# Experts in pairs with half tiles side by side, sixteen pairs of weights loaded ahead, and the shared expert's products moved

## The chip, the core and the metric

The kernel runs on one core of a Trainium2 chip. The metric is the device time of one execution in microseconds, lower is better.

## What is computed

A gated cross-attention block followed by a mixture of experts, all in fp32: 8 batches of 128 tokens, 256 channels. The attention works over the 256 channels as its positions, with 16 heads of 8 rows each. Then every token goes to 6 of 64 experts and to a shared one.

```python
x = x + tanh(g_xattn) * attention(layernorm(x), ctx, mask, Wq, bq, Wk, bk, Wv, bv)      # 16 heads, head size 8
h = layernorm(x)
probs = softmax(h @ gate_w.T)                            # 1024 tokens x 64 experts
topk_w, topk_idx = top_k(probs, 6); topk_w /= sum(topk_w)
routed = sum over the 6 chosen e: topk_w * (silu(h @ w1[e].T) @ w2[e].T)   # w1: 64 x 176 x 256, w2: 64 x 256 x 176
shared = (silu(g) * u) @ shared_down.T                   # g, u: 1024 x 352 each, from h @ shared_gate_up.T
out = x + tanh(g_ffn) * (routed + shared)
```

## The kernel before

All engines have their own hand-written program; semaphores order them. SyncE (SP) issues most loads, each engine's instructions run in the order written, and SP's DMA queue serves its transfers in that order too.

**Attention.** A list of steps `a` sets the order. Step `a` below 128 computes the scores of one head of batch `a // 16` (L1173), of which VectorE takes the maxima (L935); from step 24 on every second step recomputes the scores of a pair of heads with the maximum folded in (L1195), ScalarE takes the exponential (L751), and every fourth step multiplies with the values (L1211), where four heads of 32 columns each stand side by side. The dictionary `events` puts other work between them: `max`, `out`, `back` (the output back to tokens), `tokens` (transposes for the router, L1242), `router` (L1247) and `place` (L1157: the slot of each token at each of its experts). The scores and events use three banks in turn (`RING`). The operands of the scores are laid in `q_st` and `k_st`, three buffers of each, through HBM: projections (L1095), their split into a high and a low part (`full`, `high`, `low`), `send_parts`, and `load_stacks` three batches ahead. For each batch but the last, GpSimd normalizes the tokens (L607), makes the one-hot rows of the chosen experts (`ranks`, L346 to L353) and scatters each token with its six expert numbers into `slots` in HBM, 1024 places of 1072 bytes an expert (`dispatch`, six scatters, L588). ScalarE's queue writes blanks to the first 128 places of every expert beforehand, 16 transfers at steps 6, 10, ... 66 (L718); `place(0)` on VectorE waits for all.

**Shared expert.** `shared_up(j)`, j = 0 to 5, makes three column groups for each half of the batches (8 passes of 512 columns), tanh on ScalarE (L711) and two products on VectorE (L877, L878) follow. Steps 132, 141 and 150 hold j = 0, 1, 2; the others stand behind attention. `shared_down(b)` (L1147, 6 passes of 256 columns) makes batch b's product and VectorE adds it to `x_sb` (L882). All eight stand ahead of the experts.

**Experts.** 66 tiles of up to 128 tokens: one for each expert and two for experts with more (`OVER`; a loop for still more stands at the end). PE's order for a tile is the transposes of tile n+3's rows (L1293), the second product of tile n (L1312, two matmuls over 88 rows each, 256 columns) and the first product of tile n+2 (L1303, four matmuls with 88 columns of weights, 128 tokens). ScalarE copies the transposed rows (L763), makes tanh (L770) and copies the product out (L776, `take_y`) to one of four buffers `y_sb`. VectorE finishes silu (L1044) and works out where each row goes (L1024 to L1029), GpSimd scatters the rows to `routed` (L621). SP loads `w_sb2`, 8 slots, an expert's weights in two transfers (96 partitions of 3456 bytes, 32 of 1408), and four buffers of `rows`. The first eight experts' weights are loaded from `b_done` 56 on, that is after seven of eight batches' pairs.

**End.** SP loads `routed` back as `y6` (8 transfers), VectorE weights and adds the six products of five batches to `x_sb` (L1070), ScalarE weights those of batches 1, 3 and 5 and PE adds them, with `x_sb` as the seventh, through the identity (L1345). The output is stored a batch at a time.

## Time and profile before

| what | value |
|---|---|
| median of 3 runs | 413.7 us (405.61 to 414.1) |
| the profiled execution, its own time | 408.86 us |
| its span | 407.1 us |
| mean granted TensorE clock | 0.939 of full |
| busy: PE, VectorE, ScalarE, GpSimd | 337.2, 236.3, 176.3, 197.4 us |
| HBM read, written | 54.07 MB, 30.65 MB |

The profiled execution's own time stands beside its span: 1.8 us lie before the first and after the last recorded instruction. Busy time is the sum over an engine's instructions; a chain of waits is followed back from the last instruction. GB/s and the DMA's share are over the core's 16 DMA engines.

### The profile page before, as it was taken

The page shows a single profiled execution, that of the slowest core. Times are in us where ns is not written, and L with a number is a line of the kernel's source. Part 1 is how long each engine was busy: PE and PEld are TensorE (multiplying, and loading weights), DVE is VectorE, ACT ScalarE, POOL GpSimd, SP SyncE. Part 2 cuts the span into 40 slices and gives each one's busy share as a digit, 9 for nine tenths or more (in the row PEclk, how much of TensorE's full clock was granted, in tenths as well). Part 3 has the DMA queues.
Part 4 walks back from the last instruction along what each step waited for, and adds up shares of the span by engine and source line. Part 5 has one row for each costly group of instructions (what it writes and reads, how often), then busy time and mean ns, then how long its engine had stood idle before and what let it go on. Part 6 is the DMA issues. An engine that isn't in the chain of part 4 may idle for free.

```text
span 407.1 us, 7992 instructions
## 1 busy us (share of the span) xinstructions
PE 337.2 (83%) x2211; PEld 243.4 (60%) x2211; DVE 236.3 (58%) x654; ACT 176.3 (43%) x349; POOL 197.4 (48%) x260
## 2 busy tenths in 40 slices
PE   3069697989999999897587799999999999899065
PEld 1047464565655655454333689888878888788053
DVE  5899775878788785334456344434434443344175
ACT  5002275656566566661001045555545454455052
POOL 8947101153868778587863124444434444343200
...
GB/s 164 253 276 326 314 336 317 166 217 123 135 148 54 185 12 82 131 252 68 27 94 108 29 157 274 273 287 291 280 283 281 282 272 269 258 255 137 149 420 167
DMA packets 47757, 83.00 MB, mean 204 GB/s; under 512 B 8567, under 2 KB 35168, under 8 KB 46696
## 3 DMA queue, kind: packets, MB, share of 16 engines
...
q14 instruction: 15, 0.12, 0.1%
HBM read 54.07 MB, written 30.65 MB: 208 GB/s over the span
## 4 chain that ended last, share of the span: by engine, by line
PE 43%; DMA 21%; DVE 20%; issue 5%; SPq 5%; POOL 3%; ACT 1%; DVEq 1%; ACTq 0%; POOLq 0%
DMA rows<-slots 12%; PE score L1303 8%; DVE mx L935 6%; PE b L1173 5%; PE b L1211 5%; PE score L1195 5%; PE score L1312 4%; PE b L1312 4%; DMA y<-routed 3%; DMA q_st<-q_parts 3%; PE b L1135 3%; PE b L1293 3%; DVE xn L833 2%; DVE x_sb L1070 1%; PE score L1135 1%
## 5 line engine op out<-in xcount | busy, mean ns | idle before, releaser
L621 POOL DMA_INDIRECT routed<-y_sb,s_idx x66 | 64.1, 971 | 87.3 <-ACT y_sb L776 66.1
L935 DVE TENSOR_REDUCE mx<-b 128x2 f32<-128x512 f32 x128 | 83.1, 684 | 17.8 <-PE b L1173 17.8
L751 ACT ACTIVATE probs<-score 128x1024 f32<-128x1024 f32 x64 | 65.3, 1025 | 53.9 <-PE score L1195 53.5
L1173 PE MATMUL b<-k_st,q_st 126*128 126x256 f32 x256 | 61.0, 340 | 15.8 <-DMA q_st<-q_parts 11.2
L1044 DVE SCALAR_TENSOR_TENSOR hs<-th,score 88x256 f32<-88x256 f32 x66 | 27.5, 417 | 72.7 <-ACT th L770 70.2
L1303 PE MATMUL score<-xe,w_sb 128*88 128x128 f32 x528 | 68.7, 273 | 1.2 <-ACT xe L763 1.2
L1303 PEld LDWEIGHTS score<-xe,w_sb 128*88 128x88 f32 x528 | 63.8, 156 | 7.2 <-issue 1.6
L1173 PEld LDWEIGHTS b<-k_st,q_st 126*128 126x128 f32 x256 | 41.8, 203 | 37.2 <-DVE mx L935 17.6
L588 POOL DMA_INDIRECT slots<-xn,slot_u x48 | 47.9, 997 | 25.8 <-issue 13.7
L1195 PE MATMUL score<-q_st,k_st 128*128 128x512 f32 x128 | 43.1, 421 | 4.3 <-DMA q_st<-nm 4.3
L770 ACT ACTIVATE th<-score 88x256 f32<-88x256 f32 x66 | 25.1, 380 | 30.8 <-PE score L1303 30.7
L1312 PE MATMUL score<-w_sb,hs 88*128 88x256 f32 x132 | 34.6, 384 | 0.6 <-issue 0.2
L1211 PE MATMUL b<-probs,v_pad 128*32 128x256 f32 x512 | 34.3, 385 | 0.0
L1312 PE MATMUL b<-w_sb,hs 88*128 88x256 f32 x132 | 34.1, 380 | 0.1
L763 ACT ACTIVATE xe<-b 128x256 f32<-128x256 f32 x66 | 25.0, 379 | 18.5 <-PE b L1293 17.7
L1293 PE MATMUL b<-ident,rows 128*128 128x128 f32 x132 | 27.3, 289 | 5.0 <-DMA rows<-slots 3.8
L1312 PEld LDWEIGHTS score<-w_sb,hs 88*128 88x128 f32 x132 | 22.4, 190 | 3.7 <-issue 1.7
L1195 PEld LDWEIGHTS score<-q_st,k_st 128*128 128x128 f32 x128 | 20.8, 198 | 5.9 <-DMA q_st<-nm 4.7
L1312 PEld LDWEIGHTS b<-w_sb,hs 88*128 88x128 f32 x132 | 22.4, 190 | 2.2 <-DVE hs L1044 0.5
L1211 PEld LDWEIGHTS b<-probs,v_pad 128*32 128x32 f32 x512 | 13.3, 109 | 17.0 <-issue 8.2
L577 POOL TENSOR_SCALAR v_pad<-vals,mask_c 128x128 f32<-128x128 f32 x16 | 9.6, 615 | 27.1 <-PE b L1211 27.0
L1345 PE MATMUL b<-y,ident 128*128 128x256 f32 x36 | 10.6, 455 | 13.5 <-ACT y L805 13.5
...
## 6 DMA issues: line engine op xcount, KB each, us to landing
...
slots<-prod ACTq DMA_DIRECT2D x16, 536.0 KB, 5.8
...
```

The lines of the kernel that those rows point to most:

```text
L588: pool.indirect_dma_start(out=slots, out_offset=bass.IndirectOffsetOnAxis(ap=slot_u[:, b, k:k + 1], axis=0), in_=xn[:, b, :], in_offset=No ...
L621: pool.indirect_dma_start(out=routed, out_offset=bass.IndirectOffsetOnAxis(ap=s_idx[:, e.r:e.r + 1], axis=0), in_=y_sb[:, e.r % 4, :], in_ ...
L751: act.activation(probs[:, p % 4, 0:1024], score[p % 2][:, :], ACT.Exp, scale=1.0 / ROOT).then_inc(exp_done, 1)
L770: act.activation(th[:, e.r % 2, :], bank[3 + e.r % 2][0:IC, 0:2 * P], ACT.Tanh, scale=0.5).then_inc(th_done, 1)
L935: dve.tensor_reduce(mx[:, b % 2, :, h % 2 * HP + h // 2], bank[a_bank[a]].rearrange("p (c s) -> p c s", c=TC), AX.X, ALU.max).then_inc(max ...
L1044: dve.scalar_tensor_tensor(hs[:, e.r % 2, :, :].rearrange("p c n -> p (c n)"), th[:, e.r % 2, :], 1.0, bank[3 + e.r % 2][0:IC, 0:2 * P], A ...
L1173: last = mm(bank[a_bank[a]][:, c * T:(c + 1) * T], q_st[b % 3][0:AROWS, h % 2 * HP + h // 2, c * P:(c + 1) * P], k_st[b % 3][0:AROWS, h // ...
L1195: last = mm(score[p % 2][:, c * 2 * T:(c + 1) * 2 * T].rearrange("p (u t) -> p u t", u=2), k_st[b % 3][:, h // 2, c * P:(c + 1) * P], head ...
L1211: last = mm(bank[6][32 * i:32 * i + 32, 0:T], v_pad[:, b % 2, c, 4 * g + i, :], pr[:, i % 2, c, :], start=(c == 0), stop=(c == TC - 1))
L1293: last = tr(bank[7 * (e.r % 2)][:, k * P:(k + 1) * P], rows[:, e.r % 4, k * P:(k + 1) * P], ident[:, :])
L1303: last = mm(bank[3 + e.r % 2][0:IC, c * P:(c + 1) * P], w1_sb[:, e.r % WR, k, c * IC:(c + 1) * IC], xe[:, e.r % 2, k, :], start=(k == 0), ...
L1312: last = mm(bank[5 + e.r % 2][:, 0:T], hs[:, e.r % 2, c, :], w2_sb[0:IC, e.r % WR, c, :], start=(c == 0), stop=(c == 1))
```

## The change

- **Experts in pairs.** One step now does two experts (`PAIRS` = 33). The 176 inner columns are cut in 128 and 48 (padded to 64) instead of 88 and 88. The first product has four matmuls of 128 columns of weights and four of 64 columns, the two experts' tails at PSUM partitions 0 and 64 of one range. The second product takes the two experts' 48-row tails at partitions 0 and 64 first, into two banks, and then their 128-row parts. tanh and silu's product run once a pair, over 384 columns with 128 partitions; the rows' copy once, over 512. `y_sb` keeps four buffers, that is two pairs, and there are now four banks for y. PE's order in a step is transposes of pair n+2, first product of n+1, second of n.
- **Weights.** A pair's weights lie as one row of 5888 bytes a partition (112 partitions), and 4864 bytes for the last 16. `w_sb2` has 16 slots of pairs and lies over attention's buffers. SP loads pairs 0 to 3 when the parts are sent, and 4 to 7, 8 to 11, 12 to 15 as the pairs of heads of batches 5, 6 and 7 are done; in the loop pair n+15 follows when pair n-1's second product is done. Rows are loaded as pairs, four ahead, and stand before the weights in a step.
- **Shared expert.** No `shared_up` is left in attention: up(0) stands behind `back` of batch 7, up(1) behind its `router`, the others behind the counts. The eight products down move behind the experts, five for VectorE to add, three (batches 1, 3, 5) kept in PSUM with `x_sb` added, to which the weighted rows are added later. The factor of tanh(g_ffn) moves into `s_h`.
- **Attention's events.** Projections j = 2 to 7 become events at steps 5, 7, 20, 22, 34, 36, with the three banks in turn; `place` and others move by some steps; `ranks` of batches 5 and 6 move from GpSimd to VectorE; blanks are written at steps 10, 14, ... 70; the 19 small instructions of `g_off` and `lim` become three, and the values of `taken` that GpSimd waits for are later ones.

```diff
+        for j, a in ((2, 5), (3, 7), (4, 20), (5, 22), (6, 34), (7, 36)):
+            events.setdefault(a, []).append(("proj", j, 0))
...
+            back, tokens, router, place = ((51, 57, 61, 69) if b < RANKS_ON_POOL else (51, 57, 60, 66) if b < B - 2 else
+                                           (51, 58, 60, 70) if b == B - 2 else (49, 53, 56, None))
...
-        blanks_at = {6 + 4 * n: n for n in range(E // 4)}
-
-        up_at = {NA + 4 + 9 * j: j for j in range(SC)}
-        DOWNS = STEPS - 8
+        blanks_at = {10 + 4 * n: n for n in range(E // 4)}
+
+        up_after = {("back", B - 1, 0): 0, ("router", B - 1, 0): 1}
...
+                    both = w_pair[bass.ds(e.v, 1)].rearrange("o p n -> p (o n)")
+                    sp.dma_start(w_sb2[0:ROWS_T, slot, :], both[0:ROWS_T]).then_inc(w_in[slot], 16)
+                    sp.dma_start(w_sb2[ROWS_T:P, slot, 0:2 * WE], both[ROWS_T:P, 0:2 * WE]).then_inc(w_in[slot], 16)
...
-            sp.wait_ge(b_done, NP - 8)
-            for e in range(WR):
-                load_weights(Ex(0, e))
-            sp.wait_ge(b_done, NP)
+            for j in range(4, B):
+                sp.wait_ge(parts_out[j], PARTS_OUT[j % 2])
+            for n in range(4):
+                if n:
+                    sp.wait_ge(b_done, NP - 8 * (3 - n))
+                for e in range(4 * n, 4 * n + 4):
+                    load_weights(Pair(e))
...
             def take_y(e):
-                act.wait_ge(s2, e.v + 1)
-                if not first(e, 4):
-                    act.wait_ge(y_out[e.r % 4], 16 * e.use(4))
-                act.activation(y_sb[:, e.r % 4, :], bank[5 + e.r % 2][:, 0:T], ACT.Copy).then_inc(y_done, 1)
+                for i in range(2):
+                    act.wait_ge(s2, e.tile(i) + 1)
+                    if not first(e, 2):
+                        act.wait_ge(y_out[y_ring(e, i)], 16 * e.use(2))
+                    act.activation(y_sb[:, y_ring(e, i), :], y_bank(e, i), ACT.Copy).then_inc(y_done, 1)
...
-            experts(act, [(0, take_y), (L_S1, tanh), (L_X, take_x)])
+            experts(act, [(L_X, take_x), (L_S1, tanh), (0, take_y)])
...
+                h = bank[3 + e.r % 2]
+                for i in range(2):
                     for k in range(TC):
+                        mm(h[:, i * P:(i + 1) * P], w_inner(slot, i, k), xe[:, e.r % 2, i * TC + k, :],
+                           start=(k == 0), stop=(k == TC - 1))
+                for k in range(TC):
+                    for i in range(2):
+                        last = mm(h[64 * i:64 * i + 64, 2 * P:3 * P], w_inner(slot, i, k, True), xe[:, e.r % 2, i * TC + k, :],
+                                  start=(k == 0), stop=(k == TC - 1))
...
+                for i in range(2):
+                    mm(y_bank(e, i), hs[64 * i:64 * i + TAIL, e.r % 2, 2 * P:3 * P], w_outer(slot, i, True),
+                       start=True, stop=False)
+                for i in range(2):
+                    mm(y_bank(e, i), hs[:, e.r % 2, i * P:(i + 1) * P], w_outer(slot, i),
+                       start=False, stop=True).then_inc(s2, 1)
```

On PE, an expert tile in the loop before (`rows_in` is the landing of rows, `xe_done` ScalarE's copy of them transposed, `hs_done` the hidden values, `y_done` the product's copy):

```order
L1293 MATMUL b<-ident,rows 128x128 [waits xe_done,rows_in0]
L1293 MATMUL b<-ident,rows 128x128
L1312 MATMUL score<-w_sb,hs 128x256 [waits y_done,hs_done]
L1312 MATMUL score<-w_sb,hs 128x256
L1303 MATMUL score<-xe,w_sb 88x128 [waits hs_done,xe_done,w_in4]
L1303 MATMUL score<-xe,w_sb 88x128 x3
```

A step of the loop now, two tiles (L1312 are the transposes, L1324 and L1328 the first product's full parts and tails, L1342 and L1345 the second product's tails and full parts):

```order
L1312 MATMUL b<-ident,rows 128x128 [waits xe_done,rows_in0]
L1312 MATMUL b<-ident,rows 128x128 x3
L1324 MATMUL score<-xe,w_sb 128x128 [waits hs_done,xe_done,w_in15]
L1324 MATMUL score<-xe,w_sb 128x128 x3
L1328 MATMUL score<-xe,w_sb 64x128 x4
L1342 MATMUL score<-w_sb,hs 128x256 [waits y_done,hs_done]
L1342 MATMUL b<-w_sb,hs 128x256
L1345 MATMUL score<-w_sb,hs 128x256
L1345 MATMUL b<-w_sb,hs 128x256
```

The second product stands last in the step, and each product has a group of half tiles and a group of full ones.

On PE between the counts of tokens and the experts, before (L1135 is `shared_up`, L1271 to L1277 make the plan of extra tiles, L1147 is `shared_down`; six such products follow in all):

```order
L1135 MATMUL score<-ctx_sb,sgu_sb 128x512 [waits xt_done,ld_shared]
L1135 MATMUL score<-ctx_sb,sgu_sb 128x512 x3
L1271 MATMUL score<-extra,tri_f 64x1 [waits beg_in]
L1135 MATMUL score<-ctx_sb,sgu_sb 96x512 [waits sh_done,xt_done,ld_shared]
L1135 MATMUL score<-ctx_sb,sgu_sb 96x512
L1135 MATMUL b<-ctx_sb,sgu_sb 96x512 x2
L1275 MATMUL score<-t_in,iota_p 1x47 [waits plan_in]
L1276 MATMUL score<-t_c,ones_f 1x47
L1277 MATMUL score<-extra,ones_f 1x1
L1147 MATMUL b<-sd_sb,s_h 128x256 [waits acc_done,plan_done,sh_done]
L1147 MATMUL b<-sd_sb,s_h 128x256 x2
L1147 MATMUL score<-sd_sb,s_h 128x256 [waits sh_done]
```

The same place now (L1164 is `shared_up`, L1286 to L1292 the plan, L1312 the first transposes of expert rows):

```order
L1286 MATMUL score<-extra,tri_f 64x1 [waits beg_in]
L1164 MATMUL score<-ctx_sb,sgu_sb 128x512 [waits sh_done,xt_done]
L1164 MATMUL score<-ctx_sb,sgu_sb 128x512 x3
L1290 MATMUL score<-t_in,iota_p 1x47 [waits plan_in]
L1291 MATMUL score<-t_c,ones_f 1x47
L1292 MATMUL score<-extra,ones_f 1x1
L1164 MATMUL score<-ctx_sb,sgu_sb 96x512 [waits sh_done,xt_done]
L1164 MATMUL score<-ctx_sb,sgu_sb 96x512
L1164 MATMUL b<-ctx_sb,sgu_sb 96x512 x2
L1312 MATMUL b<-ident,rows 128x128 [waits rows_in0,sh_done,lim_done]
```

No product down is left there, and one more `shared_up` is (two more stand ahead of these rows, ahead of `tokens` of batch 7 and behind its `router`).

On SP, where the weights loaded ahead end and the rows begin, before (`s2` is the second product's end, `xpose` the transposes', `idx` the rows' goals):

```order
L439 DMA w_sb<-in_w_a 96x864
L440 DMA w_sb<-in_w_b 32x352
L456 DMA rows<-slots 128x268 [waits dispatched,b_done]
L456 DMA rows<-slots 128x268 x3
L456 DMA rows<-slots 128x268 [waits idx,xpose] x3
L439 DMA w_sb<-in_w_a 96x864 [waits s2]
L440 DMA w_sb<-in_w_b 32x352
L456 DMA rows<-slots 128x268 [waits idx,xpose]
```

And now (112x1472 and 16x1216 are a pair's weights):

```order
L464 DMA w_sb<-in_w_pair 112x1472
L465 DMA w_sb<-in_w_pair 16x1216
L478 DMA rows<-slots 128x2x268 [waits dispatched]
L478 DMA rows<-slots 128x2x268 x3
L478 DMA rows<-slots 128x2x268 [waits idx,xpose] x2
L464 DMA w_sb<-in_w_pair 112x1472 [waits s2]
L465 DMA w_sb<-in_w_pair 16x1216
L478 DMA rows<-slots 128x2x268 [waits idx,xpose]
```

Sixteen pairs instead of eight tiles stand ahead of the rows, and in the loop rows stand ahead of the weights.

## Rows read from the trace of the kernel before

**Rows 1.** The page's first line.
```profile
span 407.1 us, 7992 instructions
```

**Rows 2.** Chain of waits, attention: start us, us, engine and line.
```profile
103.84 0.66 PE b L1232 x4
...
155.78 0.66 PE b L1232 x4
...
162.99 3.43 PE b L1135 x8
...
173.37 3.44 PE b L1135 x8
...
181.16 0.93 PE score L1195 x4
```

**Rows 3.** Chain of waits, from attention to the experts.
```profile
193.45 2.90 POOL mask_bc L348 x6
...
201.87 3.52 PE score L1135 x4
205.39 2.64 PE b L1135 x4
...
230.56 1.31 PE score L1147 x6
...
232.43 0.45 PE b L1293 x2
```

**Rows 4.** Chain of waits, experts.
```profile
241.43 0.88 PE score L1303 x8
242.30 0.22 PE b L1293 x2
242.52 0.86 PE b L1312 x4
243.39 0.88 PE score L1303 x8
...
258.19 6.99 DMA rows<-slots
...
374.44 0.24 ACT y_sb L776
```

**Rows 5.** Chain of waits, the end.
```profile
379.46 2.09 DMA routed<-y_sb,s_idx
...
385.05 13.57 DMA y<-routed
```

**Rows 6.** Windows: PE, PEld, DVE, ACT, POOL, PEclk, DMA share, GB/s.
```profile
200.00:216.00 16.00, 13.78 (x46) 6.34 (x44) 10.33 (x42) 1.41 (x4) 10.26 (x11) 0.68 0.22 81
...
386.00:398.00 12.00, 7.57 (x25) 6.28 (x26) 8.73 (x18) 6.62 (x17) 0.00 (x0) 0.63 1.02 418
240.00:370.00 130.00, 125.00 (x835) 108.36 (x834) 55.27 (x237) 65.58 (x179) 57.61 (x60) 1.00 1.04 274
```

**Rows 7.** DMA issues: KB each, median us from issue to landing.
```profile
slots<-prod ACTq DMA_DIRECT2D x16, 536.0 KB, 5.8
...
routed<-y_sb,s_idx POOLq DMA_INDIRECT x66, 6.9
```

**Rows 8.** Timeline, last blanks issued and the first placing.
```profile
91.19 0.38 ACTq L718 DMA_DIRECT2D slots<-prod  x1
...
97.44 0.54 DVE L888 TENSOR_TENSOR prod<-mask_bc,b 128x384 f32<-128x384 f32 x1
```

**Rows 9.** Groups by line: busy us, mean ns, idle before, releaser.
```profile
L751 ACT ACTIVATE probs<-score 128x1024 f32<-128x1024 f32 x64 | 65.3, 1025 | 53.9 <-PE score L1195 53.5
...
L588 POOL DMA_INDIRECT slots<-xn,slot_u x48 | 47.9, 997 | 25.8 <-issue 13.7
...
L763 ACT ACTIVATE xe<-b 128x256 f32<-128x256 f32 x66 | 25.0, 379 | 18.5 <-PE b L1293 17.7
```

**Rows 10.** Chain of waits, one group of products with the values.
```profile
166.87 1.00 PE b L1211 x16
```

463 lines of the change are left out of this document (241 added, 222 removed).

## The prediction

> **What bounds the kernel now.** I read the page first, then the chain of waits in order of time, then the stages with the windows view, then the groups by line and the DMA issues. The span is 407.1 us; the execution that was profiled took 408.9, so 1.8 us lie around the span [rows 1]. All sums below are made against 408.9. The median of the three runs shown is 413.7 and their lowest 405.6, so the profiled execution sits in the lower half of its own spread, and my number does too.
>
> The chain of waits cuts the span into four stages. Up to the last pair of heads at 181.2 runs attention, one batch in (155.78 - 103.84)/3 = 17.3 us [rows 2]. From there to 232.4, where the first transposes of expert rows start, the chain goes through the router of the last batches, the placing of tokens and the shared expert: 51.3 us in which PE works, GpSimd places and both wait for each other [rows 2, 3]. From 232.4 to the last copy of an expert's product at 374.4 are the experts, 142.0 us for 66 tiles, 2.15 us a tile [rows 3, 4]. The rest, 32.7 us of span, is the scatter's landing, the load of y6 and the last sums [rows 5].
>
> In the experts two limits stand close together. A tile whose inputs are there costs PE 0.22 for the transposes, 0.88 for L1303 and 0.86 for L1312: 1.96 us, and the rows at 241.43 and 243.39 are that far apart. The missing 0.19 a tile is the DMA's: the chain goes over a 6.99 us load of rows several times, and from 240 to 370 the engines of the DMA are never free (share 1.04, 274 GB/s) [rows 4, 6]. So taking work from PE alone would gain little here; the bytes have to leave the stage too, and this change does both.
>
> **Term 1, attention to the last pair of heads.** Two of the shared expert's six steps up (`shared_up`) leave attention: 3.43 and 3.44 us, both on the chain, the second just as the first [rows 2]. That is -6.9. The projections of four double batches move from a crowd at the start into the batches, the same matmuls in other banks; their parts are now sent later, ahead of the reload of the third batch's stacks on SP's queue, and the preloads of weights share the DMA with the last loads of maxima. I put +1.5 for these, between -1 and +5. The writes of blanks move four steps (step: 17.3/16 = 1.08 us) back, and `place(0)`, which waits for all of them on VectorE, one step forward. Now the last is issued at 91.2 and `place(0)` runs at 97.4; then it is issued at 95.5 and wanted at 96.4, and a blank takes 3.4 to 5.8 us to land (5.8 is the median issue; 97.4 - 91.2 bounds the last one at 6.2 now) [rows 7, 8]. VectorE, with the maxima behind it and PE behind those, stands for 2.5 to 5 us, less what the three banks hide: +2.6, bounds 0 and +5. Term 1: -2.8, bounds -8 and +3.
>
> **Term 2, from the last pair to the experts.** I walk along PE's order. With the step up gone that stood between `place(5)` and `tokens(6)`, and with the one-hot rows (`ranks`) of batches 5 and 6 on VectorE (six comparisons take 2.90 us on GpSimd, on the chain [rows 3]), `back(7)` comes 9.2 us after the last pair where it came 11.2 after. Then up(0) 3.5, tokens(7), place(6), to 15.7; router(7) and up(1), under which VectorE makes the ranks of batch 7, to 20.0; place(7) and the counts 2.9, to 22.9; four more steps up at 3.5 and the small plan products 0.4: 37.3. Before it was 51.3: what is gone is mainly the eight products down (4 x 1.30 in one piece at the end, with four waits among them, ahead of 232.4 [rows 3]) and up(3), which cost 3.52 + 2.64 = 6.2 instead of 3.5: PE had stood behind GpSimd's comparisons, and the clock of 200 to 216 is 0.68, a mean of its two levels of 1.2 and 2.4 GHz [rows 3, 6]. Next late is GpSimd: a dispatch is six scatters at (47.9 + 13.7)/48 = 1.28 us [rows 9]. Two in a row from 15.7 end at 31.1; 2.1 for their landing and 2.1 for the first rows (the price of the scatter at 379.46 for both [rows 5]) make 35.3, 2 us ahead of PE. Term 2: -14.0. Bounds: -18 if one of the steps up hides in waits, -6 if two or three steps up fall on the low clock (2.7 each) or the preload's 16 x 0.737 = 12 MB delay the dispatch.
>
> **Term 3, the experts.** PE's work for a pair of tiles: transposes 4 x 0.11 = 0.44; the full parts of the first product 4 x 0.22 = 0.87, the two tails of 64 columns, if they share the array, 2 x 0.22 = 0.43; the tails of the second product, 48 rows at partitions 0 and 64, 0.43 if they share it, and its full parts 0.86. That is 3.03 against 3.92 for two tiles. That column groups share the array is in the trace: 16 passes of L1211, each 256 columns, took 1.00 us, and four such passes of L1312 take 0.86 one after another, so 16 alone would take 3.4 [rows 4, 10]. That row groups do is shown by no row; 0.43 if not. A change of grouping costs something: the 16 passes in four rounds should last 0.86 and last 1.00, so 0.14 is lost around them. Three changes a pair at 0.1 make a step of 3.3 us.
> The Trainium skill, "TensorEngine Tiling (Array Packing)", section Key Properties, states that a change of tiling mode drains TensorE, which speaks against mixing full and half tiles in each pair. The trace agrees, with the 0.14 us above as the size; at that price three times the sum would grow by 33 x 0.12 = 4 us.
>
> The DMA per pair: weights (2 x 128 x 608 + 112 x 256) x 4 bytes = 0.737 MB, rows 2 x 128 x 1072 bytes = 0.274, the scatter 2 x 128 x 1024 = 0.262. Sixteen pairs are loaded ahead, so 17 of 33 pairs are loaded within the loop. Rows and scatter at today's 274 GB/s: 1.96 us. The weights' price is unknown, as lines of 5888 bytes stand in no row: at 274 GB/s 2.69 us, at the 418 GB/s of y6's lines of 6144 bytes 1.76 [rows 6]. I take 2.24, between them, since the length is y6's but the 112 and 16 partitions are uneven as today's 96 and 32. A pair with weights: 4.2 us (3.7 to 4.65), a pair without 1.96. SP's queue is in order, so the rows of pair n+4 lie behind the weights of pair n+14. They are asked for three steps ahead, 9.9 us, of which 5.2 are a landing under load (2.1, 0.95 and one pair's weights); 4.7 us of backlog pass before PE waits. So the first 17 steps last 17 x 4.2 - 4.7 = 66.7, the 16 later ones 16 x 3.3 = 52.8, the filling 2.5: 122.0 against 142.0. Term 3: -20.0, bounds -30.6 (PE alone: 33 x 3.3 + 2.5 = 111.4) and -10 (weights at 274 GB/s, row groups not shared).
> ScalarE and VectorE don't bound it: a copy of 256 columns costs 0.38 and one of 1024 costs 1.03 [rows 9], so the four of a pair (512, 384, 256, 256 columns) cost 1.9 of 3.3 us. But the wait added there is close: y_sb keeps four buffers, now two pairs, and `take_y` of pair n+2 waits for the landing of pair n's scatters, with the copy of the next pair's rows and tanh queued behind it on ScalarE, and PE behind those. Two steps must hold the landing, 6.9 us, one more issue on GpSimd, 1.28, and 0.3 of copy and signals: 8.5, or 4.2 a step, no more than the DMA's own pace. The landing is the median of today [rows 7].
>
> **Term 4, the end.** The products down (8 x 1.3 = 10.4 us, twice that at 1.2 GHz) run while the scatters land and y6 comes in, from 374 to 398.6 in the rows; their cover is the 13.57 us of y6 and the 6 us ahead of it [rows 5]. Without that cover they would cost 4 to 10. I put +0.5 for the second scatter of the last pair; bounds -1 and +5.
>
> **The sum.** 408.9 - 2.8 - 14.0 - 20.0 + 0.5 = 372.6 us.
>
> **The rivals.**
> A. The preload and longer lines take the DMA out altogether and PE sets all 33 steps. For it: 418 GB/s in y6, and less to load in the second half. Against: 274 GB/s over 130 us, with uneven partitions. 142.0 - 111.4 = 30.6 instead of 20.0: 362.0.
> B. The half tiles don't run side by side, so the change doesn't do what it says. For it: no row shows row groups. Against: [rows 10]. The step is 3.03 + 0.43 + 0.43 + 0.3 = 4.2 in all 33: 138.6 + 2.5 = 141.1, a gain of 0.9; the time is 391.7.
> C. The middle doesn't shrink: preloads, dispatch and low clock eat the 14.0. For it: the clock of 0.68 [rows 6]. Against: PE now has work at each wait. 386.6.
> D. Slower: the scatter's landing, longer than now, sets the pace of all pairs through y_sb's ring. Its place is `take_y` on ScalarE. At a landing of 8.7 us a step is (8.7 + 1.6)/2 = 5.15, the stage 170 + 2.5 = 172.5 instead of 142.0, the time 408.9 - 2.8 - 14.0 + 30.5 + 0.5 = 423.1. It makes the kernel slower by over 2% from a landing of about 8.3 us on. For it: landings of 6.9 at the median with the DMA full [rows 7]. Against: the last one takes 2.1 us, once the loads are over [rows 5], as in the second half of the new loop.
> The Trainium skill, "DMA: Bandwidth & Descriptors", section Queues, rings and completion order, says that each DMA engine turns round-robin between the queues that have work, a packet at a time; by that a scatter would wait for few packets of SP's queue and D could not happen. The trace agrees only in part: the landing trebles, from 2.1 to 6.9 us, when the loads run.
>
> **How the numbers follow.** The forecast 0.46, A 0.22, B 0.11, C 0.13, D 0.04, other 0.04. The forecast's own bounds give 361 to 386; the range also takes in A and most of B: 353 to 395. A measurement of this kernel tells about 2%, 8 us, from no change. A, B, C and the forecast lie over 2% below 408.9, the other cases I put within 2%: faster 0.92, within 2% 0.04, slower 0.04.
>
> **What would show it.** PE's first transposes of expert rows at about 215 us; rows of the new kernel's stage spaced 3.3 us a pair in its second half and about 4 in its first, with PE waiting for rows<-slots or ScalarE for the scatter there; L1328 and L1342 in half the time of single passes; no wait of the last sums for PE. Term 1 is wrong if the last pair starts after 182, term 2 if the stretch up to the transposes is over 43 us, term 3 if the steps of the first half take 3.3 (then A) or those of the second half 4.2 (then B).

## The result, and the profile after

The changed kernel takes 401.7 us at the median of its runs (393.2 to 406.4) where the kernel before, on the same chip, takes 407.4 (405.5 to 414.1). The ratio is 0.974, with a 95% interval of 0.967 to 0.982. The forecast was 372.6 us, with a range of 353 to 395: the time lies above it. The profiled execution took 398.75 us. The executions of one kernel spread by some per cent, and a ratio compares only those within 1.5% of each kernel's fastest, while a median is over all of them.

First the page's first line, for [rows 1]:
```profile
span 396.9 us, 6753 instructions
```
The span is 10.2 us shorter. Now the chain of waits of the changed kernel (start us, us, engine and line), up to the experts. L1214 is the scores of a pair of heads, L1164 `shared_up`, L1312 the transposes of expert rows; it answers to [rows 2, 3].
```profile
68.48 3.90 DMA q_st<-q_parts
...
86.49 5.40 DMA q_st<-q_parts
...
96.61 4.13 DMA slots<-prod
...
150.49 8.47 DMA q_st<-nm
...
171.55 7.43 DMA q_st<-nm
...
192.31 0.47 PE score L1214 x2
...
202.46 5.49 PE score L1164 x8
...
217.74 5.36 PE score L1164 x12
...
232.54 1.68 issue
234.22 0.64 PE b L1312 x4
```
The last pair of heads starts at 192.2 (181.2 before), the first transposes at 234.2 (232.4 before). The first five rows are all transfers in attention. TensorE waits for four of them, and VectorE for the blanks (`slots<-prod`), with TensorE behind it. The loads of `q_parts` stand on the chain of the kernel before too, for 6.37 and 4.93 us. `q_st<-nm` is 16 KB of row maxima, yet two of them stand on the chain for 8.5 and 7.4 us.

Next the waits between 234 and 366 us (in total, times, longest):
```profile
POOL routed L651 <- DVE s_idx L1057: 51.4, 32, 6.1
...
ACT y_sb L805 <- DMA routed<-y_sb,s_idx: 36.8, 19, 4.3
DVE t_sel L1052 <- DMA routed<-y_sb,s_idx: 26.9, 13, 4.0
...
PE score L1324 <- issue: 6.9, 5, 2.5
```
ScalarE's copy out of the second product (L805) waits 19 times for a scatter, which is rival D's place. And the windows of the stage's two parts, for [rows 6]: the DMA share is 1.00 in the first and 0.40 in the second, and TensorE is idle for 7.7 us of the first and 0.4 of the second.
```profile
core 0: us, PE busy (x) PEld busy (x) DVE busy (x) ACT busy (x) POOL busy (x), PEclk, DMA share, GB/s
240.00:315.00 75.00, 67.27 (x502) 51.85 (x500) 28.40 (x120) 29.04 (x71) 34.03 (x35) 0.98 1.00 279
315.00:360.00 45.00, 44.58 (x343) 34.87 (x344) 20.75 (x93) 23.09 (x50) 24.30 (x25) 1.00 0.40 117
```
One step of a pair in the second part, again the chain; L1324 and L1328 are the first product's full parts and tails, L1342 and L1345 the second product's tails and full parts. It answers to [rows 4]:
```profile
335.24 0.44 PE b L1312 x4
335.68 0.89 PE score L1324 x8
336.57 0.59 PE score L1328 x8
337.16 0.41 PE score L1342
...
337.58 0.21 PE score L1342
...
337.79 0.63 PE score L1345 x2
338.42 0.43 PE b L1345 x2
338.85 0.44 PE b L1312 x4
```
From 335.24 to 338.85 is 3.61 us a pair, and most steps have this length. In the first part they don't. From the eighth on, the starts of L1324 are 5.0, 3.7, 6.2, 5.3, 3.6, 3.6, 4.9, 3.7, 5.0, 3.7, 4.6, 3.7 and 5.0 us apart: 4.5 at the mean. The end, for [rows 5]:
```profile
366.39 2.35 DMA routed<-y_sb,s_idx
368.95 2.07 DMA routed<-y_sb,s_idx
...
375.90 12.52 DMA y<-routed
```

By the prediction's own cuts (its 374.4 is the third last copy of L776; the same copy is now at 363.7), in us of span:
```
                                    before   forecast   after   change
start to the last pair of heads      181.2     178.4    192.2    +11.1
last pair to the first transposes     51.3      37.3     42.0     -9.3
transposes to the third last copy    142.0     122.0    129.5    -12.5
to the end                            32.7      33.2     33.2     +0.5
```

### The profile page after: what moved, and what is told of

Its sections match the earlier page's. It is cut to its first block, busy times and chain, and to the rows that moved or that the text cites. A ratio compares the mean times of both kernels' runs of the same rounds, so it can differ in the third digit from the quotient of the medians.

```text
span 396.9 us, 6753 instructions
## 1 busy us (share of the span) xinstructions
PE 324.5 (82%) x2211; PEld 220.9 (56%) x2211; DVE 223.7 (56%) x622; ACT 161.3 (41%) x283; POOL 190.1 (48%) x242
## 4 chain that ended last, share of the span: by engine, by line
PE 56%; DMA 18%; DVE 13%; SPq 5%; issue 5%; ACT 1%; ACTq 1%; DVEq 1%; POOL 1%; POOLq 0%
PE score L1324 7%; PE b L1196 6%; PE score L1214 5%; DMA q_st<-nm 5%; DVE mx L969 5%; PE b L1230 5%; PE score L1164 5%; PE score L1328 5%; PE b L1345 4%; PE score L1345 4%; DMA q_st<-q_parts 4%; PE b L1312 3%; DMA routed<-y_sb,s_idx 3%; DMA y<-routed 3%; PE b L1342 3%
## 5 line engine op out<-in xcount | busy, mean ns | idle before, releaser
L1196 PE MATMUL b<-k_st,q_st 126*128 126x256 f32 x256 | 60.8, 339 | 22.1 <-DMA q_st<-q_parts 16.7
L1196 PEld LDWEIGHTS b<-k_st,q_st 126*128 126x128 f32 x256 | 42.2, 203 | 46.1 <-DMA q_st<-q_parts 17.3
L1214 PE MATMUL score<-q_st,k_st 128*128 128x512 f32 x128 | 44.1, 430 | 7.8 <-DMA q_st<-nm 7.8
L1073 DVE SCALAR_TENSOR_TENSOR hs<-th,score 128x384 f32<-128x384 f32 x33 | 18.3, 554 | 42.1 <-ACT th L798 39.4
L1324 PE MATMUL score<-xe,w_sb 128*128 128x128 f32 x264 | 36.0, 280 | 7.2 <-issue 6.9
L1324 PEld LDWEIGHTS score<-xe,w_sb 128*128 128x128 f32 x264 | 32.6, 194 | 8.6 <-issue 8.5
L1052 DVE SCALAR_TENSOR_TENSOR t_sel<-rows,iota_e 128x6 f32<-128x6 f32 x66 | 14.6, 221 | 27.2 <-DMA routed<-y_sb,s_idx 26.9
L1214 PEld LDWEIGHTS score<-q_st,k_st 128*128 128x128 f32 x128 | 21.4, 204 | 9.4 <-DMA q_st<-nm 8.7
L805 ACT ACTIVATE y_sb<-score 128x256 f32<-128x256 f32 x33 | 12.8, 387 | 31.6 <-DMA routed<-y_sb,s_idx 23.2
L1230 PEld LDWEIGHTS b<-probs,v_pad 128*32 128x32 f32 x512 | 13.9, 113 | 20.0 <-issue 11.4
L1342 PE MATMUL score<-w_sb,hs 48*128 48x256 f32 x66 | 23.5, 436 | 1.3 <-DVE hs L1073 1.3
L798 ACT ACTIVATE th<-score 128x384 f32<-128x384 f32 x33 | 16.3, 493 | 18.4 <-PE score L1328 18.4
L1342 PE MATMUL b<-w_sb,hs 48*128 48x256 f32 x66 | 23.5, 437 | 0.0
L1328 PE MATMUL score<-xe,w_sb 128*64 128x128 f32 x264 | 22.2, 290 | 0.0
L805 ACT ACTIVATE y_sb<-b 128x256 f32<-128x256 f32 x33 | 12.7, 384 | 22.7 <-DMA routed<-y_sb,s_idx 13.6
L1345 PE MATMUL score<-w_sb,hs 128*128 128x256 f32 x66 | 21.4, 406 | 0.0
```

The lines of the kernel that those rows point to most:

```text
L805: act.activation(y_sb[:, y_ring(e, i), :], y_bank(e, i), ACT.Copy).then_inc(y_done, 1)
L1196: last = mm(bank[a_bank[a]][:, c * T:(c + 1) * T], q_st[b % 3][0:AROWS, h % 2 * HP + h // 2, c * P:(c + 1) * P], k_st[b % 3][0:AROWS, h // ...
L1214: last = mm(score[p % 2][:, c * 2 * T:(c + 1) * 2 * T].rearrange("p (u t) -> p u t", u=2), k_st[b % 3][:, h // 2, c * P:(c + 1) * P], head ...
L1230: last = mm(bank[6][32 * i:32 * i + 32, 0:T], v_pad[:, b % 2, c, 4 * g + i, :], pr[:, i % 2, c, :], start=(c == 0), stop=(c == TC - 1))
L1324: mm(h[:, i * P:(i + 1) * P], w_inner(slot, i, k), xe[:, e.r % 2, i * TC + k, :], start=(k == 0), stop=(k == TC - 1))
L1328: last = mm(h[64 * i:64 * i + 64, 2 * P:3 * P], w_inner(slot, i, k, True), xe[:, e.r % 2, i * TC + k, :], start=(k == 0), stop=(k == TC - 1))
```

## Experiments

Each kernel is the changed one with the edits shown. For all of them the profiles are compared by the same marks: the first matmul of the last pair of heads (L1214), of the first transposes, and of the very last copy into `y_sb` (365.7 in the changed kernel; the expectations count its stretch of 129.8 to an earlier copy, by this mark it is 131.5).
```
run            last pair  transposes  last copy  stretch   span   median us (lowest-highest)   ratio to before
changed          192.1      234.2       365.7     131.5    396.9   401.7 (393.2-406.4)           0.974
e1_max_first     184.6      225.7       358.0     132.3    388.9   392.4 (390.8-395.0)           0.962
e2_late          188.3      243.1       376.9     133.8    408.1   407.1 (402.6-410.2)           none
e3_blanks        188.6      230.8       361.9     131.1    392.9   397.4 (394.0-401.4)           none
e4_order         193.6      234.5       364.8     130.3    396.7   398.9 (394.2-399.7)           0.973
e5_ring8         194.1      236.1       366.3     130.2    397.9   398.4 (394.4-405.1)           0.968
e6_tails         195.6      237.6       368.0     130.4    399.5   400.9 (398.7-406.9)           0.978
e7_downs         190.1      238.9       368.0     129.1    397.8   406.4 (399.7-408.5)           0.996
e8_dry           194.2      235.2       355.4     120.2    385.6   386.2 (382.5-387.6)           0.941
e10_one_side     188.2      229.9       378.2     148.3    408.4   414.6 (410.3-418.2)           1.022
e11_proj         193.3      237.3       369.1     131.8    399.9   400.4 (397.4-402.8)           0.985
c2               182.4      222.3       355.8     133.5    387.5   391.5 (389.5-397.1)           0.966
c3               181.8      222.2       359.1     136.9    390.1   392.4 (390.8-395.1)           0.968
e13_paced        193.4      235.7       360.6     124.9    392.1   392.9 (388.7-400.7)           0.956
c4               182.6      224.2       350.4     126.2    381.8   383.8 (379.6-384.0)           0.938
c5               184.6      224.4       354.0     129.6    385.3   384.9 (381.5-388.4)           0.940
c6               182.3      224.0       344.1     120.1    376.0   378.1 (376.9-379.6)           0.937
```
The intervals of the ratios reach 0.004 to 0.014 to both sides; two kernels have no ratio. One thing disturbs the first column: the code is the same in nearly all of these kernels up to there, and yet batch 1 starts at 38 to 40 us in some executions and at 41.6 to 43 in others. So a difference of 4 us at the last pair shows nothing by itself, and the spacing of the batches is read instead (the first scores of each batch are L1173 in the kernel before and L1196 in the changed one):
```
starts of a batch's first scores    0     1     2     3     4      5      6      7
before                            22.7  39.9  55.3  73.2  90.2  107.0  124.3  141.7
changed                           23.1  38.1  50.8  72.4  91.9  112.5  129.8  147.1
e3_blanks                         23.4  39.4  53.3  74.7  94.4  111.6  128.6  146.5
e4_order                          23.5  38.2  52.1  72.0  91.4  112.0  129.3  146.5
e11_proj                          24.0  42.6  58.2  76.2  96.4  116.0  133.3  150.9
c6                                23.4  38.3  51.9  73.6  92.8  111.2  128.4  146.4
```

### The maxima behind the early weights

```diff
             for n in range(4):
+                sp.wait_ge(max_in, MAX_IN * (7 if n == 0 else 8))
                 if n:
                     sp.wait_ge(b_done, NP - 8 * (3 - n))
```
(`max_in` counts the loads of maxima that have landed, `b_done` the pairs of heads that are done.)

> The changed kernel, but the first four pairs' weights are asked for only when batch 6's row maxima have landed in the stack (max_in), the other twelve pairs' only when batch 7's have. Theory (term 1 failed because the maxima's small loads wait in the DMA queues behind 12 MB of early weights): the waits on q_st<-nm of 8.5 and 7.4 us in the chain fall back to about 2.2, the last pair of heads starts 5 to 7 us earlier than 192.2 (185 to 187), the experts' first transposes move with it, and the time falls from 401.7 to about 396 (398.75 to 393 for the profiled run). Rival (the late batches are slow for another reason, such as the later start of batch 4 or VectorE): the last pair stays at 191 to 193 and the time within 1 us. Second rival: the gain in attention is given back because the first sixteen pairs' weights now land after the experts begin: last pair at 186, but first product of the first pairs waits for w_sb2, time unchanged.

From batch 7's start to the last pair it took 36.2 us (148.4 to 184.6) instead of 45.0 (147.1 to 192.1). TensorE's waits of 110 to 194 us lost the one on `nm`, whose line in the changed kernel is
```profile
PE score L1214 <- DMA q_st<-nm: 7.6, 2, 4.7
```
and the loads of maxima between 140 and 180 us land like this in the changed kernel (KB, median us):
```profile
q_st<-nm ACTq DMA_DIRECT2D x4, 16.0 KB, 7.4
```
and like this in e1_max_first:
```profile
q_st<-nm ACTq DMA_DIRECT2D x4, 16.0 KB, 2.2
```
In the kernel before they also take 2.2: its early weights start at 166.9 us, after the last maxima are asked for at 162. The theory holds. Its size is less sharp than one pair of profiles makes it: in the ten profiles with early weights as in the changed kernel, itself included, this stretch takes 40.7 to 47.1 us, in the six with the weights behind the maxima 35.9 to 36.3, so the line is worth 4 to 11 us, and 8.8 against the changed kernel itself. The stretch of the experts is 0.8 us longer, so little of it is given back.

The same question from the other side, with all early weights after attention:
```diff
-                if n:
-                    sp.wait_ge(b_done, NP - 8 * (3 - n))
+                if not n:
+                    sp.wait_ge(b_done, NP)
```


> The changed kernel with all sixteen early pairs' weights asked for only after the last pair of heads (b_done = 64), as far as possible from attention. Theory (weights in attention cost about 6 us by the maxima's loads and more by the stacks' traffic): last pair of heads at 184 to 187 in place of 192.2, batches 6 and 7 take 17.3 to 18 us each again in place of 20.3 and 20.0. 12 MB at 258 to 281 GB/s then need 42 to 46 us from 186, so the first pairs are there by the first transposes (about 228), but the DMA has no lead left and the dispatch scatters of the last batches and the rows queue behind them: experts' stretch longer than 129.8 by 0 to 10. Net -4 to +5. Rival (weights in attention cost nothing): last pair stays at 191 to 193, and the net is 0 to +10.

Batch 7's start to the last pair is 36.3 us (152.0 to 188.3), as in e1_max_first, which confirms the first half. But now the 12 MB stand in the way of the tokens' dispatch. Its last scatter and the first rows, in the chain of e2_late:
```profile
220.74 7.01 DMA slots<-xn,slot_u
227.77 15.16 DMA rows<-slots
```
The stretch from the last pair to the transposes becomes 54.7 us long and the time goes up, to 407.1. Early weights are worth having in attention, if the small loads are let ahead.

### The blanks, the order of the sends, the projections

```diff
-        blanks_at = {10 + 4 * n: n for n in range(E // 4)}
+        blanks_at = {6 + 4 * n: n for n in range(E // 4)}
```


> The changed kernel with the blank rows of slots issued from step 6 on again (the kernel before's blanks_at, which is 10 in the changed one); place(0) stays where the change put it. Theory: the 4.13 us that place(0) waits for slots<-prod in the chain goes, batch 5's start comes 2 to 4 us earlier than 112.5, and half or more of it reaches the last pair of heads (192.2 to 189-191), time -1 to -3 us. Rival: the blanks then hold up the stacks of batches 1 and 2, which start later than 38.1 and 50.8 by 2 us or more, and the last pair of heads stays within 1 us of 192.2.

Batches 4 and 5 start 17.2 us apart instead of 20.6, and the 4.13 us of `slots<-prod` are no longer on the chain. So `place(0)` had waited 3.4 us for the blanks. In the six profiles with early blanks these two batches are 16.8 to 18.4 us apart, in the eleven with the changed kernel's 18.9 to 21.4, so the price lies between 0.5 and 4.6 us. Batch 2 came 1.2 us later after batch 1 (13.9 instead of 12.7), but so it did in e4_order, whose blanks are late, so this is no clear sign of the rival.

```diff
-            for j in range(4, B):
+            for j in range(4, 6):
+                send_parts(sp, j)
+            load_stacks(3)
+            for j in range(6, B):
                 send_parts(sp, j)
-            for b in range(3, B):
+            for b in range(4, B):
                 load_stacks(b)
```


> The changed kernel with SyncE's queue in another order: the parts 4 and 5 go out, then batch 3's stack is asked for, then the parts 6 and 7, then the stacks from batch 4 on (the change sends all of 4 to 7 first). Theory (batch 3 starts 72.4, 21.6 us after batch 2, because its stack's reload stands behind the sends of parts 6 and 7): batch 3 starts 1.5 to 3 us earlier, and 1 to 2.5 us of it reach the last pair of heads. Rival (the reload is held by b_done of batch 0 and by low of part 5, not by the order): batch 3 within 0.5 us of 72.4, time unchanged within 1 us.

Batch 3 starts 0.4 us earlier and the last pair isn't earlier: the rival. The stack is asked for once `b_done` allows it, at 60 us, and needs 12 us for its ten issues and landing.

The windows of TensorE around batch 3, in the kernel before
```profile
62.00:70.00 8.00, 5.38 (x43) 3.83 (x42) 4.14 (x7) 3.66 (x6) 1.18 (x2) 1.00 1.07 308
70.00:76.00 6.00, 5.41 (x50) 3.44 (x53) 4.42 (x11) 3.35 (x6) 0.00 (x0) 1.00 0.63 200
```
and in the changed one
```profile
62.00:70.00 8.00, 5.19 (x50) 3.27 (x42) 4.50 (x10) 3.41 (x5) 1.18 (x2) 1.00 0.97 291
70.00:76.00 6.00, 3.57 (x12) 2.73 (x12) 1.89 (x4) 1.28 (x2) 0.00 (x0) 0.50 0.27 87
```
show what becomes of the early start of batch 2 (4.5 us ahead): TensorE arrives at batch 3 before its stack does, stands for 5.2 us, and comes back at the lower clock (0.50), so batch 4 follows after 19.5 us and not 17.0. I thought that the early start itself did harm, and put the projections back:
```diff
-        for j, a in ((2, 5), (3, 7), (4, 20), (5, 22), (6, 34), (7, 36)):
+        for j, a in ((2, 5), (3, 7), (4, 9), (5, 11), (6, 13), (7, 15)):
```


> The changed kernel with the projections of the later double batches at steps 5, 7, 9, 11, 13 and 15 again, as in the kernel before, in place of 5, 7, 20, 22, 34 and 36. Theory (batch 3 can't start before its stack, which is asked for when the pairs of batch 0 are done at 60 and takes 12 us; the earlier start of batch 2 only lengthens TensorE's wait for it from 5.2 us, its clock falls to the lower level at 70 to 76, the next six steps take 7.7 instead of 5.9 us, and batch 4's stack is asked for later): batch 2 starts 3 to 5 us later than 50.8, yet batch 3 at 72 to 74, the clock of the stretch after it is 1.00, batch 4 starts 1 to 2.5 us after the start of batch 3 + 17.0 (not + 19.5), and the last pair of heads comes 0 to 3 us earlier. Rival (the early start is worth what it gains): every batch and the last pair come 2 to 4 us later, time +2 to +4.

This theory fell. Batch 2 starts at 58.2, batch 3 at 76.2 and TensorE still stands from 73 to 76 and runs at 0.50 from 76 to 80 us; batch 4 follows after 20.2 us. So the projections' place doesn't cure the wait. The kernel before has one too, only it is cut in two: its stack needs as long (asked for at 61.04 us, first used at 73.22; 60.62 and 72.43 in the changed kernel, 63.95 and 76.17 in e11_proj), and meanwhile TensorE waits 2.62 us for maxima, ahead of 65.3, and 0.59 us for the stack. In e11_proj it waits 3.39 us for the stack in one piece. The sum is nearly the same, 3.2 and 3.4 us, but the clock stays at 1.00 in the one and falls to 0.50 in the other. That it is the split that keeps the clock is read from these traces; no run changes it alone.

### The products moved behind the experts

```diff
+            pe.wait_ge(plan_done, 1)
+            for b in DOWN_ON_DVE:
+                if b == 4:
+                    pe.wait_ge(sh_done, 2 * SC)
+                shared_down(b)
...
-            for b in DOWN_ON_DVE:
-                shared_down(b)
```
(VectorE's `shared_add` moves with them, and `acc_done` is waited for before their banks are used.)

> The changed kernel with the five products shared_down that VectorE adds (batches 0, 2, 4, 6, 7) and their additions done between shared_up(5) and the experts, where the kernel before had them in part, in place of after them. Theory (each 3 matmuls of 256 columns, and they lie on TensorE's path there): experts' first transposes 6 to 9 us later than 234.2, the stretch after the last y copy unchanged at 33.0 because there they are hidden behind the scatters and y6 loads, time +5 to +9. Rival (TensorE waits in that place for VectorE, the plan or rows anyway): transposes within 2 us of 234.2 and the time within 2 us.

The stretch from the last pair to the transposes takes 48.8 us instead of 42.1, that is +6.7 for five of the eight products; from the last copy to the end it takes 29.8 instead of 31.2, so behind the experts the five cost at most 1.4 us. The ratio goes from 0.974 to 0.996. This part of the change does what was forecast of it.

What is missing in this stage is at its end: 1.68 us of "issue" ahead of the first transposes. The instruction's wait is for `shared_hidden(4)` on VectorE. Its timeline in the changed kernel (start, us, line, operation, idle before):
```profile
229.21 0.13 DVE L1020 CAST plan<-score 1x1 int32<-1x1 f32 x1
231.11 0.15 DVE L1025 TENSOR_SCALAR g_idx<-g_off 128x1 uint32 x1 [1.77 <-issue]
232.58 0.15 DVE L1025 TENSOR_SCALAR g_idx<-g_off 128x1 uint32 x1 [1.32 <-issue]
232.65 0.68 DVE L907 SCALAR_TENSOR_TENSOR mask_bc<-s_th,score 128x512 f32<-128x512 f32 x1
233.37 0.75 DVE L908 SCALAR_TENSOR_TENSOR s_h<-mask_bc,tg,score 128x512 f32<-128x512 f32 x1
```
The gaps of 1.77 and 1.32 us stand where the code loads four plan values into registers, two ahead of each L1025. They were moved behind the last `shared_hidden`, together with the edits of e1_max_first and e3_blanks:
```diff
+            for j in range(4, 2 * SC):
+                shared_hidden(j)
             dve.wait_ge(plan_done, 1)
             for i in range(OVER):
...
-            for j in range(4, 2 * SC):
-                shared_hidden(j)
```


> The changed kernel with three edits together: the early weights behind the maxima's loads (as in the run of that name), the blanks from step 6, and VectorE's search for the surplus tiles' rows (register loads of the plan, 3.1 us of issue) after the last two shared_hidden and not ahead of them. Theory: -7 for the first, -2 to -3 for the second, and -1.7 for the third, since TensorE's 1.68 us of issue ahead of the first transposes is its wait for shared_hidden(4) behind those register loads: last pair of heads at 181 to 184, stretch from there to the first transposes 39 to 40.5 in place of 42.0, time 387 to 391 (ratio 0.948 to 0.958). Rival: the register loads are not what TensorE waits for there, or the experts give it back at their DMA-bound steps, as more weights are on their way when they begin: 391 to 394.

The 1.68 us are gone (39.9 us from the last pair to the transposes), but the same loads now stand ahead of VectorE's first index, and the second step takes 5.1 us instead of 3.6; c3 and c5 have a step of 5.0 in the same place. The span is 1.4 us under e1_max_first's, and the ratio isn't below it. The stretch of the experts is 133.5: what comes early is handed back at long steps. With the early projections on top:

> The three edits of c2 and the early projections of e11. Theory: another 0 to 3 us by the clock after batch 3's start: 385 to 390. Rival: 2 to 4 slower than c2.

No gain either: the median is 392.4 against 391.5, and the stretch is 136.9.

### Do half tiles share the array?

```diff
-                for k in range(TC):
-                    for i in range(2):
+                for i in range(2):
+                    for k in range(TC):
                         last = mm(h[64 * i:64 * i + 64, 2 * P:3 * P], ...
```


> The changed kernel with the first product's half tiles of 64 columns in the order tile 0 k 0, tile 0 k 1, tile 1 k 0, tile 1 k 1, in place of k-outer, so that neighbours in the queue mostly stand in the same columns of the array. Theory (side by side needs neighbours in different columns): the group's time rises from 0.59 to 0.75-0.87 us (two of four can still overlap across the middle), TensorE's step from 3.61 to 3.8-3.9, the stretch 129.8 by +2 to +6, time +2 to +6. Rival (the array runs them together whatever the order, or they never shared): group 0.59, time within 1 us.

The step stays at 3.6 and the stretch within 1.1 us. The order of the four doesn't matter, which tells nothing yet of sharing. So both tiles' tails were put in the same half, with the loops in the order of e6_tails. The kernel leaves out the right rows for tile 1's tails, the amount of work is the same:
```diff
-                        last = mm(h[64 * i:64 * i + 64, 2 * P:3 * P], ...
+                        last = mm(h[0:64, 2 * P:3 * P], ...
-                    mm(y_bank(e, i), hs[64 * i:64 * i + TAIL, ...], w_outer(slot, i, True),
+                    mm(y_bank(e, i), hs[0:TAIL, ...], w_outer(slot, 0, True),
```


> The changed kernel with both tiles' half tiles in the same place of the array: the first product's 64 columns of both tiles in columns 0 to 63, the second product's 48 rows of both tiles at partitions 0 to 47 (tile 1's tails are computed from the wrong rows, the work is the same). Theory (half tiles in different columns or rows run side by side, which saves 0.87 - 0.59 us at the first product and 0.86 - 0.63 at the second): the groups take 0.87 and 0.86, TensorE's step goes from 3.61 to 4.1, and since the first part of the stage is held by the DMA at 4.4 a pair anyway, the stretch of 129.8 grows by 16 x 0.5 = 8 from the second half and by 0 to 3 from the first steps: time +8 to +11. Rival (they don't share; narrow tiles are cheaper by themselves): groups and steps stay, time within 1 us.

The same rows of the chain in e10_one_side, to be laid beside the step at 335.24 above:
```profile
336.30 0.44 PE b L1312 x4
336.74 0.89 PE score L1324 x8
337.63 1.02 PE score L1328 x8
338.65 0.63 PE b L1342 x2
339.27 0.43 PE score L1342 x2
339.71 0.63 PE b L1345 x2
340.33 0.43 PE score L1345 x2
340.77 0.44 PE b L1312 x4
```
L1328 goes from 0.59 to 1.02 and L1342 from 0.63 to 1.06: sharing is real in columns and in rows and saves 0.43 us each time, what the prediction took. The step is 4.47, now in both parts of the stage, the stretch 148.3 instead of 131.5, and the time goes up by 12.9 us at the median, more than the 8 to 11 that were expected. The rows show something else too. A group of half tiles costs 0.15 to 0.20 over its passes of 0.87 and 0.86 [rows 4], and the full tiles behind it (L1345) cost 1.06 instead of 0.86.

### What makes the long steps

ScalarE's waits for the scatter pointed at the ring of `y_sb`. It got eight buffers instead of four (`y_ring`, `s_idx` and the waits on `y_out` follow):
```diff
-        y_sb = sb("y_sb", [P, 4, T])
+        y_sb = sb("y_sb", [P, 8, T])
         def y_ring(e, i):
-            return 2 * (e.r % 2) + i
+            return 2 * (e.r % 4) + i
```


> The changed kernel with eight y_sb buffers in place of four and sixteen columns of s_idx in place of eight, so that ScalarE's copies out of the second product wait for the scatter four pairs back and not two. Theory (the long steps of 4.6 to 6.2 us in the first half are the ring of y_sb, held by scatters that take 5 to 8 us to land while weights load): ScalarE's waits at the y copy on routed fall from 36.8 us to under 10, the steps there fall to between 3.6 (TensorE) and 4.2 (weights and rows by DMA), and the stretch from the first transposes to the last y copy shrinks from 129.8 us by 6 to 9; time -6 to -9. Rival (the DMA queues themselves set these steps, and the scatters are slow because the queues are full): the waits move to w_sb2 or rows, the steps keep their mean of 4.1 in that part, and the time falls by less than 2 us.

The waits on `routed` left ScalarE, and the steps from the ninth on became an even 4.1 to 4.9; their sum is 0.9 us less, 57.1 for 13. The chain of e5_ring8 now reads
```profile
262.03 10.83 DMA rows<-slots
...
273.28 12.80 DMA rows<-slots
...
286.52 12.72 DMA rows<-slots
```
and this theory falls: the rows, behind the weights in SyncE's queue, are as late as the scatters. Next the bytes themselves; the later weights of pairs 16 to 31 were left out but for 64 columns:
```diff
-                    sp.dma_start(w_sb2[0:ROWS_T, slot, :], both[0:ROWS_T]) ...
+                    wide = slice(0, WP if first(e, WR) else 64)
+                    sp.dma_start(w_sb2[0:ROWS_T, slot, wide], both[0:ROWS_T, wide]) ...
...
```
(The transfer of the last 16 partitions is cut in the same way.)

> The changed kernel with only 64 of 1472 columns of the weights of pairs 16 to 31 loaded (the rest of the weights of those pairs is left out), so nearly all of the 12 MB that move during the experts are gone. Theory (the long steps come from DMA load, by way of late scatters): all steps fall to TensorE's 3.6 us, scatters land in 2 to 3 us throughout, the experts' stretch is 33 steps of 3.61 plus the two at the ends, about 119 to 121 us in place of 129.8, and the time falls by 9 to 11. Rival (the long steps come from the engines: the wait of ScalarE and VectorE for one another): steps of 4.6 and more remain, and the stretch stays above 126.

Every step is 3.6 and the stretch is 120.2. The window of this run:
```profile
240.00:330.00 90.00, 90.00 (x702) 70.62 (x698) 39.77 (x179) 46.36 (x100) 47.13 (x49) 1.00 0.52 145
```
So the transfers cost 11.3 us of the stage. But is it their amount or their order? The first part moves at 279 GB/s and is full, the second at 117. The weights of all 17 later pairs are asked for in the first 17 steps, while the last of them is needed at step 32. The next kernel asks for the same bytes later:
```diff
+            later = {1 + int(1.6 * m): WR + m for m in range(PAIRS - WR)}
+
             def weights_later(e):
-                if not first(e, WR):
-                    load_weights(e)
+                if e.v in later:
+                    load_weights(Pair(later[e.v]))
...
-            experts(sp, [(L_ROWS, rows_later), (L_LOAD, weights_later)], load_plan)
+            experts(sp, [(L_ROWS, rows_later), (0, weights_later)], load_plan)
```


> The changed kernel with the weights of pairs 16 to 32 asked for at the loop steps 1, 2, 4, 5, 7, 9, ... 26 (every 1.6 steps) in place of one a step from step 1 on. The bytes are the same. Theory (the experts' first half is slow because all 17 later weights are asked for in its first 17 steps and the rows of pair n+4 stand behind them in SyncE's queue; the whole stage needs 17 x 0.737 + 33 x 0.536 = 30.2 MB, at 275 GB/s 110 us, less than 33 TensorE steps of 3.61 = 119): steps of 3.6 nearly throughout, stretch from the first transposes to the last y copy 120 to 123 in place of 129.8, DMA share near 0.9 up to step 26, time -7 to -10. Rival (TensorE waits for the later weights themselves, or bursts still delay the scatters): the long steps spread over steps 8 to 30 and the stretch stays above 127.

The stretch falls by 6.6 to 124.9 us and the ratio to 0.956. It is mostly the order, 6.6 of the 11.3 us. Long steps remain, fewer and spread (4.2, 4.8, 4.5, 5.2 among 3.6 and 3.7). With the edits of e1_max_first and e3_blanks, and then with VectorE's loads moved too:

> Early weights behind the maxima's loads, blanks from step 6, and the later weights paced at one every 1.6 steps. Theory: what the earlier combination gave back at DMA-bound steps (its stretch was 133.5) comes home: last pair of heads at 183, first transposes at 223 to 224, stretch 120 to 123, then 31 to 33: span 376 to 380, time 378 to 383, ratio to the kernel before 0.92 to 0.935. Rival (the early weights landing late keep the DMA behind): stretch 127 or more, time 384 to 388.

> As c4, and VectorE's register loads of the plan after the last two shared_hidden. In the earlier combination TensorE's 1.7 us ahead of the first transposes went (39.3 us from the last pair) and came back as a second step of 5.1. Theory: the same again, so within 1 us of c4. Rival: with the DMA no longer bound it is worth its 1.7 us.

c4 runs in 383.8 us: the transposes are at 224.2 and this time not all is handed back, though its stretch of 126.2 lies between theory and rival. c5 gives nothing more, as expected. In c4 the waits are the ring's again:
```profile
ACT y_sb L808 <- DMA routed<-y_sb,s_idx: 40.1, 18, 4.8
```
while the DMA share is 0.87 and there is room. So the ring of e5_ring8 was tried once more, on top of c4:

> c4 and the eight y_sb buffers of e5. Theory: with bytes to spare in each step, the long steps that are left in c4 (sixteen over 3.6, waits of ScalarE for the scatter 40 us in sum) are the ring's, since a scatter lands late behind a burst of weights but the mean pace has room; the ring of eight, worth nothing in e5, now takes them: stretch 120 to 122 in place of 126.2, time 379 to 381, ratio 0.925 to 0.932. Rival (the DMA queues are still behind at those steps): rows or weights are waited for in their place, the stretch stays within 1.5 us of 126.2 and the ratio at 0.938.

The waits on `routed` are gone, every step is 3.6, the stretch is 120.1 as with the weights left out, and TensorE is never idle in it:
```profile
230.00:320.00 90.00, 90.00 (x701) 70.60 (x700) 39.06 (x175) 46.42 (x100) 48.13 (x50) 1.00 0.91 262
```
c6 takes 378.1 us at the median (376.9 to 379.6), against 409.3 for the kernel before on the same chip. Its ratio is 0.937, interval 0.930 to 0.944, well below the changed kernel's 0.967 to 0.982: it beats both kernels. By the ratio alone it can't be told from c4; that it is faster rests on the stretch and on the times, of which c6's longest is c4's shortest (on another chip, where the kernel before takes the same 409). The ring alone gave 1.3 us of stretch, which is nothing (e1_max_first, e3_blanks, e4_order, e6_tails, e7_downs and e11_proj, whose loads in the loop are the changed kernel's, lie between 129.1 and 132.3), the pacing alone 6.6, and the ring on top of c4 6.1.

## Why the prediction was wrong

**The sum.** The profiled time is 398.75 against 372.6: 26.2 us off, or 26.0 in the stages' table: 13.8 in term 1 (192.2 against 178.4), 4.7 in term 2, 7.5 in term 3, nothing in term 4. All four terms have the right place; the first has the wrong sign.

**Term 1 failed, and it is half of the miss.** I priced "reload, projections and preload contention" together at +1.5 with an upper bound of +5. The preload alone cost 8.8 us between batch 7's start and the last pair (45.0 against 36.2 in e1_max_first; 4 to 11 by the spread of the other profiles). The step that failed is the thought that a preload shares bandwidth: the harm is to a 16 KB load that many things wait for, and it is done by latency, 2.2 us becoming 7.4. The blanks' price was in its bounds: forecast 2.6 between 0 and 5, measured 3.4 between batches 4 and 5 (e3_blanks). The third part I didn't see at all: batch 3's stack isn't there when TensorE wants it, 2.5 us between batches 3 and 4 with the clock at 0.50. And of the 6.9 us of two `shared_up` even e1_max_first shows only 3.0 (39.2 us from batch 7 to the last pair in the kernel before, 36.2 there); the windows of that stretch tell where the other 3.9 went:
```profile
141.70:180.90 39.20, 36.74 (x277) 20.47 (x276) 22.32 (x53) 23.05 (x32) 29.40 (x48) 1.00 0.39 123
148.40:184.60 36.20, 30.23 (x267) 18.16 (x266) 23.15 (x62) 22.39 (x31) 25.85 (x40) 1.00 0.80 238
```
The first is the kernel before, the second e1_max_first. TensorE's busy time (the number behind the comma) falls by 6.5 us, nearly the 6.9, but its idle time rises from 2.5 to 6.0: it now waits 1.5 us for GpSimd's one-hot rows (L366), 1.4 and 0.7 for VectorE's slots and experts of tokens (L922, L957), and 1.7 for VectorE's scaling of attention's output (L944). The two steps had in part filled such waits. Both stood on the chain, but a step on the chain isn't worth its whole length when the next engine is close behind.

With the 0.8 that batch 3 starts earlier, 8.8 - 1.5 + (3.4 - 2.6) + 2.5 + 3.9 - 0.8 = 13.7 of the 13.8.

The Trainium skill, "DMA: Bandwidth & Descriptors", section Queues, rings and completion order, has each engine turn between its queues a packet at a time. By that a 16 KB load on ScalarE's queue doesn't stand behind all of SyncE's. The trace bears that out in part: the 644 KB transfers landed in 12.7 us at the median between 140 and 180 us, and the 16 KB among them in 7.4. But without those transfers in front they take 2.2, so another queue was no shelter; no run here shows what happens inside the engine.

**Term 2 was right in kind, 4.7 us off.** up(0) took 5.49 us, most of it at the low clock (0.63 from 202.2 to 208), where I wrote 3.5 (+2.0; the bound named it). 1.7 is VectorE's register loads ahead of `shared_hidden(4)`, which c2 moved and shifted only. The rest, 1.0, I can't place. The core of the term, the products moved out, is confirmed by e7_downs: 6.7 us for five products.

**Term 3: TensorE's step was mis-sized, and the DMA's part came out by luck.** The step was 3.3 by forecast and is 3.61. The sharing saves what I took (e10_one_side: 0.43 twice), and the cost of a change between full and half tiles was too small: 0.15 to 0.20 each, 0.6 in a step, instead of three times 0.1. In e8_dry, where TensorE alone sets the pace, the stage takes 118.4 us to the prediction's mark (235.2 to 353.6) against 111.4 for 33 steps of 3.3: 7.0 of the 7.5 us missed. The Trainium skill, "TensorEngine Tiling (Array Packing)", section Key Properties, says that a change of tiling mode drains TensorE; these rows agree. The prediction had 0.14 us for it from a row and still took 0.1; with 0.14 the step would have been 3.45, still short.

What the DMA adds over TensorE's pace was forecast as 10.6 us and measured as 11.1 (129.5 less e8_dry's 118.4). Two errors cancel in that. At a step of 3.61 the prediction's own price of 4.2 for a pair with weights, with three steps to hide its landing (3 x 3.61 - 5.2 = 5.6), adds only 17 x 0.59 - 5.6 = 4.4. But the price was too low as well: weights, rows and scatters together moved at 279 GB/s with the DMA full, so 1.273 MB a pair are 4.56 us, and by the same sum 17 x 0.95 - 5.6 = 10.5. This is an estimate from that window. In the loop the long lines brought nothing of the 418 GB/s of `y6`: the mix stayed near the 274 of the kernel before.

Rival D's place showed in every view, ScalarE's waits of up to 4.3 us at L805, and a reading of the profile after would have named it the cause. e5_ring8 says that it alone wasn't, as long as the queue was full; c6 says it was the next one, once the queue wasn't.

**Term 4** came out at +0.5, as forecast, and e7_downs shows the cover: five products cost at most 1.4 us behind the experts and 6.7 ahead of them.

**The rivals.** B (no sharing) is refuted by e10_one_side, A by the first part's long steps, C by 42.0 against 51.3, D by the sign of the stage. **The range** failed because term 1's upper bound of +3 was read from rows in which no weights moved beside the last maxima; the real value was +11.1.
